# Turning the rows of attention maxima on TensorE instead of VectorE, and the slot arithmetic two steps earlier

### What is the reference?

```python
Q, K, V = (x @ w + b for w, b in ((wq, bq), (wk, bk), (wv, bv)))
Q, K, V = (t.reshape(B * H, S, D) for t in (Q, K, V))          # H = D = 16, S = 512
attn = softmax(einsum('bqd,bkd->bqk', Q, K) / sqrt(D), axis=-1)
ctx = einsum('bqk,bkd->bqd', attn, V).reshape(B, S, E)
x = layernorm(x + layernorm(ctx @ wo + bo + x) * gamma + beta)
Q, K, V = x @ Wq.T + bq, c @ Wk.T + bk, c @ Wv.T + bv          # c: the second input
att = einsum('bsd,btd->bst', Q, K) / 16 + (beta_risk + beta_prio - beta_impl) * phi
x = layernorm(x + softmax(att) @ V)
values, experts = top_k(x @ router_w.T, 2)                     # 8 experts, 256 -> 1024 -> 256
x = layernorm(x + sum(softmax(values) * (gelu(x @ w1.T + b1) @ w2.T + b2)[experts]))
```

### What was edited?

The block transpose of the maxima on VectorE at step 4 (L1110), the store of its result to `maxima` in device memory and the load from there into `q_high` go. TensorE transposes the maxima at step 7 by four matmuls with the identity into bank 1 of `pv`, ScalarE copies the 8 rows to `mrow` at step 7, and one transfer takes them straight into `q_high`. The router's matmuls at step 8 use the same bank, and now wait for that copy. The slot arithmetic of the unit before in route (`late`) moves on VectorE from step 3 to step 1, and the scatters that use it on GpSimd from step 7 to step 5.

```diff
--- before.py
+++ after.py
@@ -110,7 +110,6 @@
 
         sorted_x = nc.dram_tensor("sorted_x", (NE * REGION + P, XW), F32).ap()
         values = nc.dram_tensor("values", (4, P, G * VW), F32).ap()
-        maxima = nc.dram_tensor("maxima", (4, 2 * HEADS * NJ, P), F32).ap()
         sums = nc.dram_tensor("sums", (T + P, E), F32).ap()
 
 
@@ -179,7 +178,6 @@
         mx = sb("mx", [P, 2 * HEADS * NJ], F32)
         mx_parts = mx[:].bitcast(F32R).rearrange("p (j h t) -> p h j t", h=HEADS, t=2)
         mrow = sb("mrow", [P, S], F32)
-        mx_turned = mrow[:, 0:2 * HEADS * NJ]
         ot = sb("ot", [P, S], F32)
         prec = sb("prec", [P, NJ * HEADS], F32)
         cx = sb("cx", [P, E], F32)
@@ -255,6 +253,7 @@
 
         osum = pv[:, 0, :]
         oq = pv[:, 1, :]
+        mrow_t = pv[:, 1, :]
         scores8 = pv[:, 1, 0:NE]
         prefix = pv[:, 1, NE:2 * NE]
         totals = pv[:, 1, 2 * NE:3 * NE]
@@ -280,7 +279,7 @@
         s_mxq = sem("max_scores")
         s_red = sem("max_reduced")
         s_mt = sem("max_transposed")
-        s_md = sem("max_rows_stored")
+        s_mrow = sem("max_row_written")
         s_mr = [sem(f"max_rows_moved{g}") for g in range(4)]
         s_qkt = sem("exp_scores")
         s_exp = sem("exp_written")
@@ -470,13 +469,6 @@
                     if not (f.among_first(4)):
                         sp.wait_ge(s_pv, at(16 * f.n - 48))
                     sp.dma_start(values[f.r], xv.rearrange("p g w -> p (g w)")).then_inc(s_vd, 16)
-                u = st_["row"]
-                if u.real():
-                    sp.wait_ge(s_mt, at(u.n + 1))
-                    if not u.among_first(4):
-                        sp.wait_ge(s_mr[u.r], at(16 * u.b))
-                    sp.dma_start(maxima[u.r].rearrange("c (g r) -> g c r", r=HT), mx_turned).then_inc(s_md, 16)
-                if f.real():
                     if not (f.among_first(4)):
                         sp.wait_ge(s_qkt, at(16 * f.n - 48))
                     sp.dma_start(q_high[f.r][1:P:D, :].bitcast(F32), q_high[f.r][3:P:D, :].bitcast(F32)).then_inc(s_hd[f.r], 16)
@@ -489,9 +481,8 @@
                                      values[f.r].rearrange("(h s) (g w) -> g s h w", s=HT, g=4)[g4]).then_inc(s_vs[f.r], 16)
                 u = st_["row"]
                 if u.real():
-                    sp.wait_ge(s_md, at(16 * u.n + 16))
-                    sp.dma_start(q_high[u.r][1:P:D, :].bitcast(F32).rearrange("h (j t) -> h j t", j=NJ),
-                                 maxima[u.r].rearrange("(j h) t -> h j t", j=NJ)).then_inc(s_mr[u.r], 16)
+                    sp.wait_ge(s_mrow, at(u.n + 1))
+                    sp.dma_start(q_high[u.r][1:P:D, :].bitcast(F32), mrow[0:2 * HEADS, :]).then_inc(s_mr[u.r], 16)
                 if f.real():
                     sp.wait_ge(s_qkt_t, at(2 * f.n + 2))
                     for t in range(2):
@@ -632,7 +623,7 @@
                             pool.wait_ge(s_x1, at(attn.n))
                         pool.tensor_tensor(xb[:, 0, :], xin[:, attn.r, :], bo[:], ALU.add).then_inc(s_xb, 1)
                         pool.tensor_tensor(xb[:, 1, :], xin[:, attn.r, :], beta[:], ALU.add).then_inc(s_xb, 1)
-                    late = placed(k, 7, route)
+                    late = placed(k, 5, route)
                     if late:
                         pool.wait_ge(s_rd, at(7 * late.n + 7))
                         pool.wait_ge(s_pl2, at(late.n + 1))
@@ -717,6 +708,8 @@
                     last.then_inc(s_x1t, 1)
                 if k == 3 and attn.real():
                     pe.wait_ge(s_ot, at(attn.n + 1))
+                    if row.real():
+                        pe.wait_ge(s_mrow, at(row.n))
                     if route.real() and not route.first():
                         pe.wait_ge(s_rd, at(7 * route.n - 5))
                     for c in range(NJ):
@@ -756,6 +749,14 @@
                     for e in range(ET):
                         last = nc.tensor.matmul(pz[:, 0, :], qxt[:, e, :], kx[:, bass.ds(par * (ET * S) + e * S, S)], start=e == 0, stop=e == ET - 1)
                     last.then_inc(s_s, 1)
+                if k == 7 and row.real():
+                    if attn.real():
+                        pe.wait_ge(s_c, at(attn.n + 1))
+                    pe.wait_ge(s_xm, at(2 * row.n + 2))
+                    pe.nop(nofuse=True)
+                    for j in range(NJ):
+                        last = nc.tensor.transpose(mrow_t[0:2 * HEADS, j * P:j * P + P], mx[:, 2 * HEADS * j:2 * HEADS * j + 2 * HEADS], identf[:])
+                    last.then_inc(s_mt, 1)
                 if k == 10 and attn.real():
                     bank(1, s_l1, 4 * attn.n + 1)
                     for e in range(ET):
@@ -789,7 +790,9 @@
 
                 if route.real():
                     pe.wait_ge(s_x2te, at(route.n + 1))
-                    if attn.real():
+                    if row.real():
+                        pe.wait_ge(s_mrow, at(row.n + 1))
+                    elif attn.real():
                         pe.wait_ge(s_c, at(attn.n + 1))
                     else:
                         pe.wait_ge(s_rd, at(7 * route.n - 5))
@@ -916,6 +919,11 @@
                     for par in range(2):
                         last = act.activation(cxt[64 * par:64 * par + 64].rearrange("p e (h s) -> p e h s", h=HEADS), v[:, par], ACT.Copy)
                     last.then_inc(s_ct, 1)
+                if k == 7 and row.real():
+                    act.wait_ge(s_mt, at(row.n + 1))
+                    if not row.first():
+                        act.wait_ge(s_mr[row.plus(-1).r], at(16 * row.plus(-1).b + 16))
+                    act.activation(mrow[0:2 * HEADS, :], mrow_t[0:2 * HEADS, :], ACT.Copy).then_inc(s_mrow, 1)
                 if k == 0 and cross.real():
                     act.wait_ge(s_of1, at(cross.n + 1))
                     if not cross.among_first(2):
@@ -1103,11 +1111,6 @@
                     if not front.first():
                         dve.wait_ge(s_vd, at(16 * front.n))
                     dve.tensor_tensor(xv[:, :, 0:D], groups(pz[:, 1, 0:E]), groups(bqkv[:, 2 * E:3 * E]), ALU.add).then_inc(s_q32, 1)
-                if k == 4 and row.real():
-                    dve.wait_ge(s_xm, at(2 * row.n + 2))
-                    if not row.first():
-                        dve.wait_ge(s_md, at(16 * row.n))
-                    dve.transpose(mx_turned, mx[:]).then_inc(s_mt, 1)
                 if k == 5 and attn.real():
                     average(attn)
                 if k == 7 and cross.real():
@@ -1175,7 +1178,7 @@
                     dve.wait_ge(s_pf, at(route.n + 1))
                     dve.tensor_tensor(base[:], prefix, cnt[:], ALU.add).then_inc(s_rd, 1)
                     dve.tensor_tensor(cnt[:], cnt[:], totals, ALU.add).then_inc(s_rd, 1)
-                late = placed(k, 3, route)
+                late = placed(k, 1, route)
                 if late:
                     g = late.r % 2
                     c0 = 7 * late.n
```

### What does the profiler show before the change?

The page is one execution under the profiler, slowest core; times in us unless marked ns, Lnnn a source line. Parts: engine busy times, 40 slices in busy tenths (PEclk is TensorE's granted clock), DMA queues, the critical chain, the costliest instruction groups (busy, mean ns, idle before and its releaser), DMA issues. The chain is left out here.

```text
span 1384.2 us, 31864 instructions
## 1 busy us (share of the span) xinstructions
PE 1268.5 (92%) x9526; PEld 908.6 (66%) x9527; DVE 863.1 (62%) x2380; ACT 769.3 (56%) x1593; POOL 399.5 (29%) x560
## 2 busy tenths in 40 slices
PE   3788999999999999999999897879999999999990
PEld 1334545555555555555555466879999999999990
DVE  2557888888888888888888564234433444334444
ACT  0045666666666666666666771535555555555554
POOL 4011323333333333333333423132222322222223
PEclk8589999999999999999999899989999999999995
DMA  5224232323232323232322313656666666666656
GB/s 148 86 87 158 97 118 73 115 75 115 76 117 73 106 84 108 79 109 80 105 78 65 135 46 111 218 139 200 207 197 190 193 201 205 198 190 194 201 137 250
DMA packets 107376, 185.66 MB, mean 134 GB/s; under 512 B 34992, under 2 KB 75184, under 8 KB 97040
## 3 DMA queue, kind: packets, MB, share of 16 engines
q1 hardware_dynamic: 93504, 165.38, 36.8%
q0 software_dynamic: 13776, 19.09, 6.5%
HBM read 126.21 MB, written 32.45 MB: 115 GB/s over the span
## 5 line engine op out<-in xcount | busy, mean ns | idle before, releaser
L999 ACT ACTIVATE b_arena<-p_pe 128x1024 f32<-128x1024 f32 x256 | 262.0, 1023 | 250.0 <-PE p_pe L825 246.2
L1218 DVE TENSOR_REDUCE b_nmx<-p_pm 128x2 f32<-128x1024 f32 x256 | 311.7, 1218 | 52.0 <-PE p_pm L820 51.7
L820 PE MATMUL p_pm<-b_halves 32*128 32x512 f32 x1024 | 195.4, 457 | 41.2 <-DVE b_nmx L1218 28.5
L667 POOL DMA_INDIRECT sums<-b_vx,b_kept x71 | 119.5, 1683 | 339.8 <-DMA sums<-b_vx,b_kept 305.8
L825 PE MATMUL p_pe<-b_halves 32*128 32x512 f32 x1024 | 190.6, 448 | 4.0 <-ACT b_arena L999 4.0
L820 PEld LDWEIGHTS p_pm<-b_halves 32*128 32x128 f32 x1024 | 80.5, 190 | 159.7 <-DVE b_nmx L1218 94.0
L891 PE MATMUL p_pv<-b_w_high,b_hidden_high 128*128 x568 | 165.3, 291 | 0.0
L893 PE MATMUL p_pv<-b_w_high,b_hidden_low 128*128 x568 | 161.0, 283 | 0.0
L892 PE MATMUL p_pv<-b_w_low,b_hidden_high 128*128 x568 | 160.0, 282 | 0.0
L1026 ACT ACTIVATE b_vx<-p_pe,b_b 128x128 f32<-128x128 f32 x280 | 79.8, 368 | 116.7 <-PE p_pe L875 116.6
L875 PE MATMUL p_pe<-b_x2t,b_arenaf 128*128 128x128 f32 x1120 | 132.9, 278 | 10.8 <-DVE b_x2t L1271 8.3
(11 more groups left out here) (164 smaller groups left out, 2151.6 us busy)
## 6 DMA issues: line engine op xcount, KB each, us to landing
b_arenaf<-in_w SPq DMA_DIRECT2D x71, 1024.0 KB, 5.0
b_halves<-b_arena SPq DMA_DIRECT2D x128, 128.0 KB
b_xg<-sorted_x SPq DMA_DIRECT2D x71, 129.0 KB, 3.9
b_halves<-b_arena SPq DMA_DIRECT2D x32, 256.0 KB
b_phi<-in_phi SPq DMA_DIRECT2D x32, 256.0 KB, 2.9
b_arena<-in_w SPq DMA_DIRECT2D x8, 1024.0 KB, 5.2
values<-b_xg SPq DMA_DIRECT2D x32, 136.0 KB, 1.7
b_arena<-values SPq DMA_DIRECT2D x128, 34.0 KB, 2.4
```

Of the source, the lines that this page charges most:

```text
L667: pool.indirect_dma_start(sums, bass.IndirectOffsetOnAxis(ap=kept[:, t.r, 1:2].bitcast(U32), axis=0), yo[:, t.r % 2, :], None, bounds_chec ...
L820: done = nc.tensor.matmul(pm[:, i, :], q[peak.r][r, j * P:j * P + P], k[peak.r][r, :], start=first, stop=last)
L999: act.activation(prob[:, c0:c0 + 2 * S], pe_[:, :, :].rearrange("p a s -> p (a s)"), ACT.Exp, scale=0.25).then_inc(s_exp, 1)
L1218: dve.tensor_reduce(nmx[:, peak.r % 2, c0:c0 + NJ + 1:NJ], pm[:, :, :], AX.X, ALU.max, negate=True).then_inc(s_red, 1)
```

### How long did it take before?

| | before |
|---|---|
| time, median of 3 runs | 1385.74 us (1384.35 to 1386.02) |
| profiled execution: its own time | 1386.02 us |
| its span in the profile | 1384.2 us |
| PE busy | 1268.5 us (92%) |
| DVE busy | 863.1 us (62%) |
| ACT busy | 769.3 us (56%) |
| POOL busy | 399.5 us (29%) |
| 200 to 600 us: PE, DVE, ACT busy | 390.85, 337.72, 260.84 us of 400 |
| 200 to 600 us: granted clock of PE | 1.00 |

### What did the forecast say?

TensorE, busy 390.85 of 400 us, was taken to bound the kernel, with its work setting the pace in steps 0 to 8 and VectorE from step 8 on. 1385.7 + 19 + 6 = about 1411 us, between 1394 and 1431.

### Did it help?

The edit cost 1.6% of the run time.

The changed kernel took 1406.68 us (median of 4 runs, 1404.05 to 1409.34) (4 runs) before: a ratio of 1.0162 with a 95% interval of 1.0131 to 1.0194, or 21.6 us more.

The account below looks back on a forecast made before the run.

Parts of the forecast that it names:

- the moved arithmetic costs its length: VectorE, slot arithmetic moved to step 1: delays what follows by 0.74 us in some 25 units, 19 us.
- the cost goes by way of the bank: Transposes of route need the bank L1105 reads; L1105 comes 0.74 us later, and the scores of step 4 behind them.
- it costs because the maximum of step 2 had started without a wait: VectorE, step 1: the maximum started right at the end of L1099, so the inserted arithmetic delays it by 0.74 us.
- TensorE's four new transposes are mostly taken in: TensorE, between step 6 and scores of step 8: about 0.60 us added, 0.2 us left in 32 units, 6 us.
- the removed transpose (0.20 us) and the trip through memory: VectorE's transpose L1110, with a wait soon after, and a memory trip nothing waits for: counted as nothing.
- The sum: Whole kernel: 1385.7 + 19 + 6 = about 1411 us.
- The rival forecast of a gain: L1105 and step 2's maximum have slack; VectorE saves 0.20 us in 32 units: about 1379 us; chance of faster 0.08.

### Why was the prediction right?

**The main cause.** The change is slower by 21.6 us (ratio 1.0162, interval 1.0131 to 1.0194) because the slot arithmetic, moved from step 3 to step 1 of VectorE, holds back a chain on which TensorE depends: maximum of step 2, addition into `xv` (L1105 before, L1113 after), then the transposes of route, which need the bank that this addition reads, then the scores of step 4. With the slot arithmetic put back, and everything else of the change kept, the kernel took 1389.69 us (1.0024); with it alone moved, 1402.91 us (1.0124).

**That the moved arithmetic costs its length of 0.74 us in some 25 units, 19 us: right.** The arithmetic fills 0.82 us in its new place, the interval between the maxima of steps 0 and 2 grew from 2.62 to 3.40 us, and the transposes of route waited 21.0 us for the reader of their bank, in 25 units. Moved alone it cost a ratio of 1.0124 (1.0075 to 1.0173), about 17 us. In its old place it had run beside TensorE's transposes and matmuls, and the maximum of step 4, behind it, waited for TensorE anyway:

```profile
402.51 1.23 DVE L1218 TENSOR_REDUCE b_nmx<-p_pm 128x2 f32<-128x1024 f32 x1 [0.38 <-PE p_pm L820]
```

It was free there. In step 1 of the kernel before, the maximum behind it had started without a wait.

**That the cost goes by way of the bank: right, with its share open.** With the transposes of route put behind the scores of step 4, the arithmetic left in step 1, the kernel took 1394.98 us, 11.7 us less than with the change. The unit lost 0.59 of the 0.78 us, and TensorE's idle time in front of this step fell from 0.84 to 0.43 us. So by this estimate the bank carries 0.4 to 0.6 us of the 0.78; part of the gain can be the new order itself, which was not tried with the arithmetic in its old place. The Trainium skill says in "PSUM — Partial Sum Buffer", section "Engine vs sequencer instructions", that VectorE's queue is strictly first in, first out and that matmuls start in program order. By that rule a wait of two small transposes holds up all scores queued behind them, and the trace agrees: in the changed kernel TensorE idles 0.84 us in front of the transposes of route, until the addition has read the bank, and the scores of step 4 start 0.34 us behind their start.

**That it costs because the maximum of step 2 had started without a wait: right.** With the arithmetic in step 0, where VectorE idles 0.69 us until the projection is there, the kernel took 1389.92 us (1.0030), as much as with the arithmetic back in step 3.

**That TensorE's four new transposes are mostly taken in, with 0.2 us of 0.60 us left in each of 32 units, 6 us: right in kind, a little too large.** The 0.2 us had not been worked out from rows, so it is in part luck that it came near. The interval behind the maximum of step 8 grew by 0.14 us, which in 32 units is 4.5 us, and the kernel with that part of the change alone had a ratio of 1.0024 (1.0001 to 1.0047), about 3 us. The room was sought in TensorE's wait before the scores of step 12, said to be 0.56 us; over the units between 200 and 600 us of the kernel before it is 5.6 us in 18 waits, 0.31 us each:

```profile
PE p_pm L820 <- DVE b_nmx L1218: 5.6, 18, 0.6
```

With the transposes added and the slot arithmetic in its old place, this wait is gone, and TensorE is busy for 394.65 of these 400 us instead of 390.85. By unit that is 0.37 us more work (23.07 for 22.70 us) and 0.22 us less idle time in a unit that is 0.15 us longer, an estimate from these shares. The delay does not reach VectorE at step 8, where the maximum has other work of VectorE ahead of it, and reaches it only by 0.14 us at step 10. The timeline of the kernel after shows it:

```profile
416.12 0.39 PE L823 MATMUL p_pm<-b_halves 32*128 32x512 f32 x1
...
416.58 0.52 PEld L800 LDWEIGHTS p_pv<-b_rw,b_x2t 128*128 128x128 f32 x4 [0.51 <-issue]
...
417.02 1.19 DVE L1221 TENSOR_REDUCE b_nmx<-p_pm 128x2 f32<-128x1024 f32 x1
...
419.31 0.39 PE L823 MATMUL p_pm<-b_halves 32*128 32x512 f32 x1
...
419.58 0.17 DVE L1169 TENSOR_TENSOR b_chosen<-b_oh 128x8 bf16<-128x8 f32 x1
...
419.80 1.23 DVE L1221 TENSOR_REDUCE b_nmx<-p_pm 128x2 f32<-128x1024 f32 x1
```

The scores of step 8 end at 416.51 and their maximum starts 0.5 us later, at 417.02. Those of step 10 end at 419.70 and theirs starts 0.10 us later, at 419.80, 0.22 us behind the start of L1169, the last operation of the choice of experts. Before, it started 0.09 us behind the start of that operation:

```profile
435.14 0.17 DVE L1166 TENSOR_TENSOR b_chosen<-b_oh 128x8 bf16<-128x8 f32 x1
435.23 1.22 DVE L1218 TENSOR_REDUCE b_nmx<-p_pm 128x2 f32<-128x1024 f32 x1
```

So it then followed VectorE's own work and now follows TensorE's. Part of what is left over may be a wait: ScalarE's copy of the rows ends at 416.47 (0.59 us from 415.88), and the router L800, which now waits for it, starts its weight loads at 416.58; the idle time of TensorE's weight loads in front of the router's lines is 15.0 us in all, 11.1 us before. How the 0.14 us divide between this wait and the matmuls was not tried.

**That the removed transpose (0.20 us) and the trip through memory are worth nothing: right.** With the slot arithmetic put back, so that the transpose and the trip are gone and nothing is late, the interval in which the transpose had stood, from the maximum of step 2 to that of step 4, is 2.87 us as before, and no other is shorter. VectorE only waits longer for TensorE there: between 200 and 600 us its idle time in front of the maxima is 11.4 us, 9.4 us before.

**The sum.** 1385.7 + 19 + 6 = 1411 us came out 4 us too high. Measured singly, the two halves cost about 17 and about 3 us by their ratios, and 21.6 us together. In the profiles, from the seventh unit to the last maximum, the moved arithmetic alone cost 19.9 us, the transposes alone 4.5 us, and both together 23.8 us, close to what was forecast. But the first six units of these three profiles took 1.9, 3.2 and 2.1 us less than those of the kernel before. Why was not tried, and with one profile of each kernel it may be chance. The rival forecast of a gain, to about 1379 us, rested on slack behind the maximum of step 2. There was none: the whole 0.78 us went into the unit.

### What carries over to other kernels?

In this pipeline of hand-placed steps a small operation cost by its place, and not by its length alone: 0.8 us of slot arithmetic was free in step 3 and in step 0, and cost about 17 us over the kernel in step 1. Before moving one, find the wait that it hid behind, then follow what its engine does next to whoever needs that result or that bank, and to what stands in that engine's queue behind. And work added to an engine that is busy for 97.7% of a stretch can still cost well under its length if another engine ends part of that stretch: four transposes of 0.60 us in all lengthened a unit by 0.15 us. To see it ahead, compare the start of each round with the end of both its producers.

### What was not expected of the hardware?

A transpose of 8 columns takes TensorE as long as one of 128: both show 273 ns in the median, four of them 0.60 us in the timeline, and only the weight load is shorter, 87 for 142 ns. The ends of matmuls are modelled in the profile.

```profile
L758 PEld LDWEIGHTS p_pv<-b_identf,b_mx x128: 83/87/130, 61.2 to 801.2; 128*8 128x8 f32 x128
L758 PE MATMUL p_pv<-b_identf,b_mx x128: 272/273/274, 61.2 to 801.3; 128*8 128x128 f32 x128
L716 PEld LDWEIGHTS p_pv<-b_identf,b_ot x128: 138/142/145, 98.4 to 838.1; 128*128 128x128 f32 x128
L716 PE MATMUL p_pv<-b_identf,b_ot x128: 272/273/328, 98.6 to 838.2; 128*128 128x128 f32 x128
```

In both rows the moving operand, the identity, is 128x128. The Trainium skill, "TensorE: Matmul & The Clock Gate", section "Part 4: PE-mode transpose", gives about 275 ns for a bf16 transpose of 128x128 within a kernel; the trace has the same for float32. On ScalarE the copy of the 8 resulting rows takes 587 ns and that of 128 rows of the same length (`ot`) 585 ns. So turning the 32 words a token of the maxima (16 values in two parts) on TensorE took as long as turning 128x512 words, where VectorE's own block transpose took 0.20 us.
